# A rebuilt quantize phase, feed-forward rows normalised ahead, and a second layer three steps behind the first

## The diff under test

The opening splits the waits for the loads: w1, w2 and the biases have a semaphore each. The absolute values are kept and compared with the threshold; a sign of +0.5 or -0.5 is made ahead of the threshold, and the transposed w1 is scaled by 2. The first 512 rows are normalised, split and transposed inside the quantize phase. Rows of constants for attention are set by VectorE and by a load where GpSimd did it. In the feed-forward, the bias b2 is no longer added to x by GpSimd: three bf16 parts of it are multiplied by ones, two matmuls a group. The rows' high part is cast on ScalarE; the low part is made by GpSimd in the first feed-forward and by VectorE in the second. The statistics of a group come one group and a step earlier, the variances, the root, the scaling and the copies of the transposes have other places among the steps, each part of the transposes has a PSUM bank of its own, and the down product runs three steps behind.

```diff
+ROW_BANK = 6
+
+
+def turn_rows(pe, m, yp, part):
+
+    bank = m.ps[:, ROW_BANK + part, :].bitcast(F16)
+    for k in range(KD):
+        for i in range(GT):
+            j = k * GT + i
+            last = pe.transpose(bank[:, j * P:(j + 1) * P], yp[:, part, i, k * P:(k + 1) * P], m.ident16[:])
+    return last
...
+def copy_rows(nc, m, yT, slot, part):
+
+    return nc.vector.tensor_copy(yT[:, slot, part].rearrange("p k t -> p (k t)"), m.ps[:, ROW_BANK + part, :].bitcast(F16))
...
+            sp.dma_start(m.ident[:], a["c_ident"]).then_inc(loaded1.sem, 16)
+            sp.dma_start(w1n, a["L0_ffn_w1"].rearrange("(c p) d -> p c d", p=P)).then_inc(loaded1.sem, 16)
+            sp.dma_start(w2n, a["L0_ffn_w2"].rearrange("(c p) f -> p c f", p=P)).then_inc(loaded2.sem, 16)
+            sp.dma_start(m.b1T[:], a["L0_ffn_b1"].rearrange("(c p) -> p c", p=P), allow_slow_non_contiguous=True).then_inc(filled.sem, 16)
+            sp.dma_start(m.b2n[:], a["L0_ffn_b2"].rearrange("(a d) -> a d", a=1).broadcast_to([BIAS_ROWS, D])).then_inc(filled.sem, 16)
             sp.wait_ge(xs.sem, 16)
             sp.dma_start(m.x[:, GT:, :], h[:, GT:, :]).then_inc(xs.sem, 16)
+            sp.wait_ge(ones_set.sem, 1)
+            ones = m.onesb[0:PARTS, None, :].broadcast_to([PARTS, STEP_BUFFERS * HG * S // P, P])
+            sp.dma_start(m.over.Kp[QK:QK + PARTS].rearrange("q r h (n t) -> q (r h n) t", t=P), ones).then_inc(set_rows.sem, 16)
...
@@ -207,39 +243,39 @@
+            sp.wait_ge(filled.sem, 32)
...
-            nc.gpsimd.memset(m.over.Kp[QK:QK + PARTS], 1.0).then_inc(cleared.sem, 1)
-            pool.wait_ge(cleared.sem, 1)
-            nc.gpsimd.memset(m.over.V[:, :, :, HD:HP], 0.0).then_inc(cleared.sem, 1)
-            pool.wait_ge(cleared.sem, 2)
-            nc.gpsimd.memset(m.over.V[:, :, :, HD:HD + 1], 1.0).then_inc(cleared.sem, 1)
+            link = linker(pool, pchain)
             pool.wait_ge(var.sem, 1)
-            refine_root(nc, linker(pool, pchain), m.var[:, 0:GT], m.rstd[:, 0:GT], m.nt[:, 0:GT]).then_inc(rstd.sem, 1)
+            refine_root(nc, link, m.var[:, 0:GT], m.rstd[:, 0:GT], m.nt[:, 0:GT]).then_inc(rstd.sem, 1)
+            pool.wait_ge(yhigh.sem, 1)
+            nc.gpsimd.tensor_tensor(yp[:, 1], y[:], yp[:, 0], ALU.subtract).then_inc(ylow.sem, 1)
 
         @block.scalar
         def _(act):
-            act.wait_ge(loaded.sem, loaded.at(80))
-            nc.scalar.activation(absw[:], w1n[:].rearrange("p c d -> p (c d)"), ACT.Abs,
-                                 accum_out=rows[:, 0:1]).then_inc(summed.sem, 1)
-            act.wait_ge(summed.sem, summed.at(1))
-            nc.scalar.activation(absw[:], w2n[:].rearrange("p c d -> p (c d)"), ACT.Abs,
-                                 accum_out=rows[:, 1:2]).then_inc(summed.sem, 1)
+            for n, (w, ready) in enumerate(((w1n, loaded1.at(32)), (w2n, loaded2.at(16)))):
+                act.wait_ge((loaded1, loaded2)[n].sem, ready)
+                w_ = w.rearrange("p c d -> p (c d)") if n == 0 else w.rearrange("p c f -> p (c f)")
+                nc.scalar.activation(absw[:, n], w_, ACT.Abs, accum_out=rows[:, n:n + 1]).then_inc(summed.sem, 1)
+            act.wait_ge(normed.sem, 1)
+            nc.scalar.copy(yp[:, 0], y[:]).then_inc(yhigh.sem, 1)
+            for n in range(2):
+                act.wait_ge(tdone.sem, tdone.at(n + 1))
+                nc.scalar.mul(m.w1qT[:, n, :], ps[:, 1 + n, :].bitcast(F16), 2.0).then_inc(copied1.sem, 1)
...
-            pe.wait_ge(summed.sem, summed.at(2))
-            pe.wait_ge(chain.sem, chain.at(1))
-            pe.matmul(ps[:, 0, 0:2], m.ones[:], rows[:], start=True, stop=True).then_inc(total.sem, 1)
-
-            for n in range(4):
-                pe.wait_ge(quant.sem, quant.at(n // 2 + 1))
-                if n >= 2:
-                    pe.wait_ge(tcopied.sem, tcopied.at(n - 1))
-                bank = ps[:, 1 + n % 2, :].bitcast(F16)
+            for n in range(2):
+                pe.wait_ge(summed.sem, summed.at(n + 1))
+                pe.wait_ge(chain.sem, chain.at(1))
+                pe.matmul(ps[:, 5 * n, 0:1], m.ones[:], rows[:, n:n + 1], start=True, stop=True).then_inc(total.sem, 1)
+
+            def turn_weights(n):
+                bank = ps[:, 1 + n, :].bitcast(F16)
                 for j in range(8):
                     if n < 2:
                         src = q1[:, j, n * P:(n + 1) * P]
...
+            pe.wait_ge(quant.sem, quant.at(1))
+            turn_weights(0)
+            turn_weights(1)
+            for part, ready in enumerate((yhigh, ylow)):
+                pe.wait_ge(ready.sem, 1)
+                turn_rows(pe, m, yp, part).then_inc(yturned.sem, 1)
+            pe.wait_ge(quant.sem, quant.at(2))
+            turn_weights(2)
+            turn_weights(3)
+
         @block.vector
         def _(dve):
             link = linker(dve, chain)
 
             link(nc.vector.memset(m.ones[:], 1.0))
+            nc.vector.memset(m.onesb[:], 1.0).then_inc(ones_set.sem, 1)
+            link(nc.vector.memset(m.over.V[:, :, :, HD:HP], 0.0))
+            link(nc.vector.memset(m.over.V[:, :, :, HD:HD + 1], 1.0))
 
             dve.wait_ge(xs.sem, 16)
-            stats, aggregate, _ = layer_norm_steps(nc, dve, m, link, m.x[:, 0:GT, :], None, GT, YS)
+            stats, aggregate, apply = layer_norm_steps(nc, dve, m, link, m.x[:, 0:GT, :], y, GT, YS)
             stats()
             aggregate().then_inc(var.sem, 1)
-            dve.wait_ge(loaded.sem, loaded.at(80))
+            dve.wait_ge(loaded1.sem, loaded1.at(32))
             link(nc.vector.tensor_copy(m.ident16[:], m.ident[:]))
-            link(nc.vector.tensor_scalar(m.b2h[:], m.b2h[:], 0.5, None, ALU.mult))
-            dve.wait_ge(total.sem, total.at(1))
-            link(nc.vector.tensor_scalar(thr[:, 0:2], ps[:, 0, 0:2], 1.0 / (F0 * D), 0.7, ALU.mult, ALU.mult))
-            link(nc.vector.tensor_scalar(thr[:, 2:4], thr[:, 0:2], -1.0, None, ALU.mult))
-
-            for n, (w, q) in enumerate(((w1n, q1), (w2n, q2))):
-                w_, q_ = w[:].rearrange("p c d -> p (c d)"), q[:].rearrange("p c d -> p (c d)")
-                link(nc.vector.tensor_scalar(below[:], w_, thr[:, 2 + n:3 + n], None, ALU.is_le))
-                ins = nc.vector.scalar_tensor_tensor(out=q_, in0=w_, scalar=thr[:, n:n + 1], in1=below[:],
-                                                     op0=ALU.is_ge, op1=ALU.subtract)
-                if n == 1:
-                    link(ins)
-                    ins = nc.vector.tensor_scalar(q_, q_, 0.5, None, ALU.mult)
-                ins.then_inc(quant.sem, 1)
-                dve.wait_ge(quant.sem, quant.at(n + 1))
-            for n in range(4):
-                dve.wait_ge(tdone.sem, tdone.at(n + 1))
-                bank = ps[:, 1 + n % 2, :].bitcast(F16)
-                if n < 2:
-                    ins = nc.vector.tensor_copy(m.w1qT[:, n, :], bank)
-                else:
-                    ins = nc.vector.tensor_copy(m.w2qT[:, :, (n - 2) * P:(n - 1) * P],
-                                                bank.rearrange("p (f q) -> p f q", f=NF))
-                ins.then_inc(tcopied.sem, 1)
+
+            def signs(w, q):
+                link(nc.vector.tensor_scalar(q, w, 0.0, 0.5, ALU.is_ge, ALU.subtract))
+
+            def ternary(n, q):
+                dve.wait_ge(total.sem, total.at(n + 1))
+                t = thr[:, n:n + 1]
+                link(nc.vector.tensor_scalar(t, ps[:, 5 * n, 0:1], 1.0 / (F0 * D), 0.7, ALU.mult, ALU.mult))
+                link(nc.vector.tensor_scalar(t, t, 1e-37, None, ALU.max))
+                nc.vector.scalar_tensor_tensor(out=q, in0=absw[:, n], scalar=t, in1=q, op0=ALU.is_ge,
+                                               op1=ALU.mult).then_inc(quant.sem, 1)
+            q1_, q2_ = q1[:].rearrange("p c d -> p (c d)"), q2[:].rearrange("p c f -> p (c f)")
+            signs(w1n.rearrange("p c d -> p (c d)"), q1_)
+            dve.wait_ge(rstd.sem, 1)
+            apply().then_inc(normed.sem, 1)
+            ternary(0, q1_)
+            dve.wait_ge(loaded2.sem, loaded2.at(16))
+            signs(w2n.rearrange("p c f -> p (c f)"), q2_)
+            ternary(1, q2_)
+            for part in range(2):
+                dve.wait_ge(yturned.sem, part + 1)
+                copy_rows(nc, m, yT, 0, part).then_inc(ycopied.sem, 1)
+            for n in range(2):
+                dve.wait_ge(tdone.sem, tdone.at(n + 3))
+                nc.vector.tensor_copy(m.w2qT[:, :, n * P:(n + 1) * P],
+                                      ps[:, 3 + n, :].bitcast(F16).rearrange("p (f q) -> p f q", f=NF)).then_inc(copied2.sem, 1)
...
-def ffn_phase(nc, m, a, sig, experts=False, begun=False):
+def ffn_phase(nc, m, a, sig, experts=False):
...
+        y, yp, yT = row_buffers(sb) if experts else m.begun
...
+        LAG = 3
...
-            def bias(g):
-                pool.wait_ge(normed.sem, normed.at(g + 1))
-                xg = m.x[:, g * GT:(g + 1) * GT, :]
```

(211 more changed lines are left out.)

21 lines of the change are left out of this document (7 added, 14 removed).

## The program it belongs to

```python
def absmean_quant(w):
    scale = jnp.mean(jnp.abs(w))
    mask = (jnp.abs(w) >= scale * 0.7).astype(w.dtype)
    return jnp.sign(w) * mask
w1_q = absmean_quant(w1)          # w1: 1024 x 256
w2_q = absmean_quant(w2)          # w2: 256 x 1024
h = jnp.einsum('bsd,fd->bsf', x, w1_q) + b1
h = jax.nn.gelu(h, approximate=False)
out = jnp.einsum('bsf,df->bsd', h, w2_q) + b2
...
x = x + 0.5 * _L0_ffn_ref(_layernorm(x, axis=-1), L0_ffn_w1, L0_ffn_b1, L0_ffn_w2, L0_ffn_b2)
x = x + _L0_attn_ref(_layernorm(x, axis=-1), L0_attn_Wq, L0_attn_bq, L0_attn_Wk, L0_attn_bk, L0_attn_Wv, L0_attn_bv, L0_attn_Wo, L0_attn_bo)
x = x + 0.5 * _L0_ffn_ref(_layernorm(x, axis=-1), L0_ffn_w1, L0_ffn_b1, L0_ffn_w2, L0_ffn_b2)
```

## The kernel as it stood

| what | us |
|---|---|
| median of 3 runs | 1565.47 (1563.86 to 1565.86) |
| profiled execution, its own time | 1566.1 |
| its span in the trace | 1564.3 |
| busy, whole span: TensorE / VectorE / ScalarE / GpSimd | 1196.2 / 1159.5 / 670.8 / 567.5 |
| stretch 0 to 36.7 (quantize, first rows): TensorE / VectorE / ScalarE / GpSimd busy; TensorE clock | 6.39 / 28.33 / 6.57 / 26.53; 1.00 |
| stretch 36.7 to 118 (first feed-forward) | 67.03 / 51.31 / 41.75 / 18.24; 0.94 |
| stretch 131 to 536 (attention and its output) | 349.34 / 267.45 / 207.07 / 41.16; 0.95 |
| stretch 536 to 662 (second feed-forward) | 77.01 / 95.42 / 71.59 / 68.99; 0.81 |
| stretch 662 to 1564.3 (experts, retention, experts) | 693.77 / 709.40 / 343.78 / 410.23; 0.89 |

### Its profile

One profiled execution on the slowest core, in us unless ns is written; L12 is line 12 of the kernel. 1 busy time (PEld: TensorE's weight loads), 2 busy tenths in 40 slices (PEclk: granted clock), 3 DMA queues, 4 the chain that ended last, 5 costly groups with the idle time before them and its releaser, 6 DMA issues. The chain is left out here.

```text
span 1564.3 us, 32717 instructions
## 1 busy us (share of the span) xinstructions
PE 1196.2 (76%) x11892; PEld 833.9 (53%) x11892; DVE 1159.5 (74%) x2338; ACT 670.8 (43%) x1532; POOL 567.5 (36%) x759
## 2 busy tenths in 40 slices
PE   2785659999998766537999993888888337999991
PEld 1453424444443533326999991444444137989990
DVE  7656766777772478776888884899898576788884
ACT  1452115666667366524665661111111025655560
POOL 6313410000000166323555532565666513444430
PEclk9998888999999888857999996999999758999996
DMA  4001850343300143312111113111100012111115
GB/s 149 1 1 40 129 114 2 56 59 51 43 2 1 55 138 122 123 55 65 45 44 47 47 34 118 35 34 35 34 28 21 3 55 69 44 45 42 47 34 172
DMA packets 63555, 87.58 MB, mean 56 GB/s; under 512 B 10658, under 2 KB 43490, under 8 KB 63330
## 3 DMA queue, kind: packets, MB, share of 16 engines
q1 hardware_dynamic: 53794, 63.77, 16.2%
q0 software_dynamic: 7488, 20.46, 4.1%
q10 hardware_dynamic: 2176, 2.10, 0.4%
HBM read 63.29 MB, written 22.81 MB: 55 GB/s over the span
## 5 line engine op out<-in xcount | busy, mean ns | idle before, releaser
L1436 ACT ACTIVATE ex_gelu<-ps,ex_biases 128x128 f32<-128x128 f32 x624 | 177.9, 368 | 190.1 <-PE ps L1392 189.3
L841 DVE TENSOR_REDUCE at_max_pieces<-ps 128x1 f32<-128x512 f32 (+3 forms) x384 | 189.9, 550 | 65.0 <-PE ps L689 49.4
L1392 PE MATMUL ps<-ex_gelu_parts,ex_weights 128*128 128x128 f16 x3744 | 221.8, 219 | 0.2 <-DVE ex_gelu_parts L1476 0.2
L823 ACT ACTIVATE expert_weights<-ps 128x512 f32<-128x512 f32 (+3 forms) x384 | 173.1, 491 | 113.6 <-PE ps L702 75.0
L1392 PEld LDWEIGHTS ps<-ex_gelu_parts,ex_weights 128*128 128x128 f16 x3744 | 212.3, 98 | 0.6 <-DVE ex_gelu_parts L1476 0.5
L1472 DVE COPY ex_weights<-expert_weights 128x2048 f16 (+1 forms) x234 | 199.2, 879 | 1.1 <-issue 1.1
L1370 POOL DMA_INDIRECT moe_out<-ex_out,slot_outputs x78 | 94.1, 1207 | 232.7 <-DVE ex_out L1509 232.7
L1364 POOL DMA_INDIRECT ex_rows<-moe_rows,slot_tokens x78 | 124.2, 1593 | 87.7 <-POOLq L1057 60.0
L150 POOL TENSOR_TENSOR newton<-rstd 128x4 f32<-128x4 f32 x36 | 10.9, 303 | 384.9 <-DVE rstd L144 382.9
L686 PE MATMUL ps<-expert_weights 96*128 96x512 bf16 (+3 forms) x384 | 117.7, 336 | 23.8 <-DVE at_max_pieces L841 16.5
L1392 PE MATMUL ps<-ex_yT,ex_weights 128*128 128x128 f16 x1872 | 120.4, 222 | 15.5 <-DVE ex_yT L1482 14.4
(11 more groups left out here) (249 smaller groups left out, 2205.5 us busy)
## 6 DMA issues: line engine op xcount, KB each, us to landing
ew_raw<-in_L_ffn_W SPq DMA_DIRECT2D x32, 512.0 KB, 3.8
expert_weights<-qk_parts SPq DMA_DIRECT2D x96, 128.0 KB, 6.6
qk_parts<-pr_parts SPq DMA_DIRECT2D x16, 384.0 KB, 2.5
moe_rows<-rt_rows SPq DMA_DIRECT2D x8, 512.0 KB, 3.0
re_expert_rows<-moe_out SPq DMA_DIRECT2D x16, 256.0 KB, 2.7
re_rotation<-in_c_rotation SPq DMA_DIRECT2D x16, 256.0 KB, 2.5
co_rows<-moe_out SPq DMA_DIRECT2D x16, 256.0 KB, 4.6
w_natural<-in_L_ffn_w SPq DMA_DIRECT2D x2, 1024.0 KB, 7.5
```

The source lines that it names most:

```text
L823: nc.scalar.activation(E[:, (s * NU + u) % 2, hh, j * P:GW], ps[:, SB + n % NSB, j * P:GW], ACT.Exp, scale=HD ** -0.5).then_inc(ex.sem, 1)
L841: nc.vector.tensor_reduce(mx[:, s % 2, hh * BT + i, bk:bk + 1], ps[:, max_bank(c), 0:width(pieces[n])], AX.X, ALU.max).then_inc(mxd.sem, 1)
L1392: last = pe.matmul(bank[:, mo * P:(mo + 1) * P], w[:, pw, k, mo * P:(mo + 1) * P], act[:, pa, k, :], start=(k == 0 and n == 0), stop=(k == ...
L1436: last = nc.scalar.activation(g32[:, n, c, :], bank[:, c * P:(c + 1) * P], ACT.Gelu, bias=bb[:, par, n, c:c + 1], scale=scale)
```

## Measured

New time over old: 0.9696, so faster.

The changed kernel takes 1518.30 us (median; 1515.79 to 1519.56) against 1565.66 us: ratio 0.9696, 95% interval 0.968 to 0.9713. The profiled execution has a span of 1516.1 us against 1564.3.

| stage | before | after | difference |
|---|---|---|---|
| opening, to the first up product | 36.74 | 25.75 | -10.99 |
| first feed-forward | 82.41 | 70.90 | -11.51 |
| attention | 417.19 | 415.77 | -1.42 |
| second feed-forward | 120.74 | 95.90 | -24.84 |
| the rest | 907.22 | 907.78 | +0.56 |

The account below looks back on a forecast made before the run. The prediction took chains across engines to bound the time where the change acts. Opening 12, first feed-forward 11 and second feed-forward 24 sum to 47 us less, later phases staying: 1518 us, range 1504 to 1536.

Parts of the forecast that it names:

- The opening, forecast 12 us less: Opening: earlier absolute values, overlapped quantising of w1 and w2, first rows prepared ahead of the barrier; 12 us less.
- the 24 forecast: Opening: about 24 us to the first up matmul, which came at 36.74 us before.
- where 2 were forecast: Head of the opening: ScalarE starts when w1 lands, about 2 us earlier, an estimate.
- The first feed-forward, forecast 11 us less: First feed-forward: cast to ScalarE, bias to eight matmuls, third step of lag; 11 us less over the phase.
- Groups of 16 to 17.5 us: First feed-forward: expected time of a group after the change; a group with nothing waiting about 16 us.
- 19.0 us apart: First feed-forward before the change: the distance at which the prediction read the groups to begin.
- VectorE's cast of 2.84 us beside the bias addition: First feed-forward: said to keep groups apart, 2.84 us beside GpSimd's bias addition against 0.69 us in the opening.
- the third step of lag: First feed-forward: the down product's third step of lag covers a late low part; no size of its own.
- The way to a slower kernel: First feed-forward: ScalarE's wait keeps TensorE at half clock, 55 us more, about 1573 us; chance of slower 0.03.
- The second feed-forward, forecast 24 us less: Second feed-forward: three times 8 or 9 us, less overlap lost, with an earlier start; 24 us less.
- Three groups of 21 us: Second feed-forward: eight steps of 2.18 us, the added cast (1.1) and the root make 21 us, from 30.1.
- the root on GpSimd: Second feed-forward: a term of about 2 us in each group's 21 us.

## Review

### Why the time was right and the reason only in part

**The main cause.** Of the 47.4 us, the largest piece is the second PSUM bank for the transposed rows, for which the prediction had no term. With one bank for both parts, transposed and copied at the old places, the changed kernel took 1542.4 us instead of 1518.3. The kernel before, given two banks and the second part's transposes behind the down product, took 1545.2 us instead of 1566.3. The bank does it and not the places: with two banks and the old places the changed kernel took 1516.8 us. With one bank, TensorE's transposes of the second part wait for VectorE's copy of the first, that copy stands behind other work of VectorE, and all of TensorE's products stand behind the transposes: 32.9 us of such waits before, none after. The bank is nearly all of the first feed-forward's gain (82.4 to 71.4 us by adding it to the kernel before) and less than half of the second's (120.7 to 110.3 us, where the whole change reaches 95.9). The opening's gain has another cause.

**The opening, forecast 12 us less, measured 11.0.** The first up product moved from 36.74 to 25.75 us, not to the 24 forecast. By the two traces the gain has two pieces. The last copy of the transposed weights ends 3.1 us earlier (25.42 instead of 28.49); at the head of its chain the loads let ScalarE start 3.4 us earlier, where 2 were forecast. And the first up product follows that copy by 0.3 us instead of 8.3, because the first rows are normalised, split and transposed by then. The miss lies in the first piece: GpSimd's subtraction of the first rows' low part began at 15.43 us and, beside VectorE, took 3.47 us (2.13 in the feed-forward); VectorE's signs of w2 behind it took 3.15 us, where those of w1 took 1.23: 1.9 us, about the miss. The Trainium skill (SBUF — State Buffer, section SBUF: two separate sides) says that GpSimd and VectorE share a port pair as an exclusive lock, which a VectorE instruction takes in a two-port mode or, against a GpSimd instruction that reads SBUF, with two SBUF inputs, and that the loser blocks wholly. This trace agrees in its times: the subtraction ends 2.0 us after VectorE's instruction before, which has two SBUF inputs (16.91 us), about its length alone, and the signs end 1.1 us after the subtraction (18.90 us), about theirs; the port mode of the signs is not shown. The constants that left GpSimd explain no part of the gain by the trace before: there GpSimd's fills of 10.33 and 3.52 us ended together with two small VectorE instructions that took 4.25 and 3.54 us beside them (0.17 each after the change), but VectorE was done at 15.7 us and stood until 16.52 for ScalarE's sums.

**The first feed-forward, forecast 11 us less, measured 11.5.** Groups of 16 to 17.5 us were forecast, and 18.3, 16.5 and 16.5 came, from first Gelu to first Gelu. That the sum came out so near is in part luck, for the start was misread: the prediction had the groups 19.0 us apart before, but that is the distance to the first group's own eighth up product. The groups were 21.2, 21.3 and 21.0 us apart, so the three gained 12.2 us; the last group was 0.7 us longer than before. The reason given was wrong in two points. VectorE's cast of 2.84 us beside the bias addition was held to keep the groups apart; yet with both left as they were, the second bank brought the stage from 82.4 to 71.4 us, and with both moved but one bank it took 83.4. And the third step of lag was to cover a late low part: with two steps the kernel took 1517.7 us, the same. The way to a slower kernel that the prediction named was ScalarE's wait in order for the normalised rows, if it kept TensorE at half clock. The wait is there (TensorE stands 3.32 us behind it in the first group), but it costs less than the waits it replaced, and the granted clock rose from 0.94 to 0.98.

**The second feed-forward, forecast 24 us less, measured 24.8.** Three groups of 21 us were forecast, from 30.1; they took 18.6, 23.4 and 23.6, so the forecast holds on average and for none of them. The mis-sized term is the root on GpSimd, put at 2 us: in the second group it runs from 542.40 us to the Gelu's low part at 547.39, both Gelu buffers are full, and the next Gelu comes 6.65 us after the last instead of 2.18 (6.77 in the third group): about 4.5 us lost each. The first group, whose root began before its first Gelu (519.76 against 520.76 us) and held the first low part up by only 0.9 us, came 2.4 us under the forecast and made up for half of what the other two were over it. As for the cause, 10.4 of the 24.8 us are the second bank's (added alone to the kernel before). The bias that left GpSimd counts too: with the addition back on GpSimd the kernel took 1529.7 us, 11.4 more, 8.8 of them in this stage. Rows made a step or two later cost 3.6 us here.

**The sum.** 47 us were forecast and 47.4 measured, with each of the three stages within about 1 us. Undone one by one, the bank (12.5 us), the bias (3.9) and the earlier rows (2.8) cost 19.2 us in the first feed-forward, which gained only 11.5: there the prices overlap and can't be added. In the second they cost 10.5, 8.8 and 3.6, in sum 22.9 of the 24.8 gained. The stage sums came near because they went by what a group costs with little wait in it, and because a start read too short and a root put too small were made up for elsewhere; which of the edits removes the waits was not asked. What stays open: the cast that moved from VectorE to ScalarE was not undone by itself, and the opening's 11.0 us are read from the traces, not from a run.

### What to carry to other kernels

Where transposes or other small matmuls in TensorE's queue wait for a copy of another engine, try a second PSUM bank first (one bank put back cost 24.1 us here, inputs made later 5.9): follow the wait back to the instruction that stands in front of the independent products. Before taking a distance between groups from a trace, count the instructions of a group. A stage's gain can come out near a forecast from a floor per group without its cause being known; the cause takes one run that undoes each edit, and a run that adds the edit alone to the old kernel.

### What the runs showed that was not expected

A lag of three steps instead of two, a change of every down product's place, is worth nothing in the whole time here (1517.7 us with two, 1518.3 with three). The root, twelve short instructions on GpSimd's in-order queue, stands in front of more urgent work: 4.5 us in each of two groups of the second feed-forward. No run moved the root alone; with all steps of the next group's rows later, the root among them, the kernel took 5.9 us more.
